# The rows of an expert's chunk: loaded in 64-feature pieces and transposed in 32x32 blocks on VectorE in place of TensorE

### What is the reference?

```
x = x + attention(layernorm(x))        # differential attention over the 8 heads of one token
x = x + experts(layernorm(x))

def experts(xf):                       # xf: 8192 x 256
    weights, idx = top_k(softmax(xf @ w_gate), 2)       # 8 experts, 2 per token
    # each expert has 1024 places; a token beyond them is dropped
    exp_x[flat_e, pos] += xf[tok]                       # 8 x 1024 x 256
    a, g = split(exp_x @ c_fc[e])                       # 256 -> 2 x 384
    h = silu(a) * g
    exp_out = h @ c_proj[e]                             # 384 -> 256
    out[token] = sum over the token's 2 places of weight * exp_out
```

### What was edited?

The chunk's features are no longer loaded as whole rows. SP issues four DMAs for a chunk, one for each 64 features: DMA `a` puts features 64a to 64a+63 of all 512 places on partitions 32a to 32a+31, 32 places on the partitions and 16 groups of places along the row (`x_blk`). A fifth DMA loads the last 8 columns of the rows (`meta`, the old layout). VectorE then transposes `x_blk` in blocks of 32x32 into `x_sq` in SBUF, with two instructions, one for the even and one for the odd features of each piece. So partition p holds features 2p and 2p+1, and the rows of `c_fc` are loaded in the same order (`(p k)` in place of `(k p)`). TensorE's `take_in` goes; `take_in_first` for chunk 0 stays and picks features in the new order. `x_hi` and `x_lo` read `x_sq` in place of PSUM, except for chunk 0. VectorE's `take_in` stands at the beginning of its step, ahead of gate 0. `e_tok` gets four buffers: VectorE waits for the additions of chunk `n-4`.

```diff
@@ buffers
-        e_tok = [sb(f"e_tok{b}", [P, CB], I32) for b in two]
+        e_tok = [sb(f"e_tok{b}", [P, CB], I32) for b in range(TOKS)]
-        xe = [sb(f"xe{b}", [P, CB, ROW]) for b in two]
+        xe0 = sb("xe0", [P, CB, ROW])
+        x_blk = [sb(f"x_blk{b}", [P, TB, 2 * SQ]) for b in two]
+        x_sq = [sb(f"x_sq{b}", [P, 2, CB * P]) for b in two]
+        meta = [sb(f"meta{b}", [P, CB, ROW - E]) for b in two]
@@
+        def features(n, b, k):
+
+            return p2_xT[k] if isinstance(n, int) and n == 0 else x_sq[b][:, k, :]
@@ SP
-                sp.dma_start(w1[e][:, :, :], c_fc[e].rearrange("(k p) f -> p k f", p=P)).then_inc(e_loaded[e], 16)
+                sp.dma_start(w1[e][:, :, :], c_fc[e].rearrange("(p k) f -> p k f", p=P)).then_inc(e_loaded[e], 16)
...
+            by_chunk = table.rearrange("(n t s) w -> n s t w", t=TB, s=SQ)
+            meta_by_chunk = table[:, E:].rearrange("(n b p) w -> n p b w", b=CB, p=P)
+
             def load_chunk(n, b):
-                past(sp, xe_transposed, n, 2, 2)
+                if not isinstance(n, int) or n > 2:
+                    past(sp, xe_transposed, n, 2, 2)
                 past(sp, hit_ready, n, 2)
                 past(sp, wsel_ready, n, 2)
                 past(sp, toks_ready, n, 2)
-                src = table.rearrange("(n b p) w -> n p b w", b=CB, p=P)
-                s = src[n] if isinstance(n, int) else src[bass.ds(n, 1)].rearrange("n p b w -> (n p) b w")
-                sp.dma_start(xe[b][:, :, :], s).then_inc(xe_loaded[b], 16)
+                src = by_chunk[n] if isinstance(n, int) else by_chunk[bass.ds(n, 1)].rearrange("n s t w -> (n s) t w")
+                for a in range(NQ):
+                    sp.dma_start(x_blk[b][a * SQ:(a + 1) * SQ, :, :], src[:, :, a * 2 * SQ:(a + 1) * 2 * SQ]).then_inc(blk_loaded[b], 16)
+                mt = meta_by_chunk[n] if isinstance(n, int) else meta_by_chunk[bass.ds(n, 1)].rearrange("n p b w -> (n p) b w")
+                sp.dma_start(meta[b][:, :, :], mt).then_inc(meta_loaded[b], 16)
@@ ScalarE, input_high
-                    nc.scalar.copy(x_hi[b][:, k, :], p2_xT[k]).then_inc(x_hi_ready, 1)
+                    nc.scalar.copy(x_hi[b][:, k, :], features(n, b, k)).then_inc(x_hi_ready, 1)
@@ TensorE
-            def take_in(n, b):
...
-                    if j == 0 and chunk_live(m, 0):
-                        if isinstance(m, int) and m == 0:
-                            take_in_first()
-                        else:
-                            take_in(m, b0)
+                    if j == 0 and isinstance(m, int) and m == 0:
+                        take_in_first()
@@ VectorE, slot_terms
+                    dve.wait_ge(meta_loaded[b], (n - b) * 8 + 16 * b)
...
-                if not isinstance(n, int) or n >= 2:
-                    dve.wait_ge(y_added[b], (n - b) * (8 * CB))
-                nc.vector.tensor_copy(e_tok[b][:, :], xe[b][:, :, COL_TOK]).then_inc(toks_ready, 1)
+                if not isinstance(n, int) or n >= TOKS:
+                    dve.wait_ge(y_added[b], (n - b) * (8 * CB) - 16 * CB)
+                nc.vector.tensor_copy(e_tok[v][:, :], facts[:, :, COL_TOK - E]).then_inc(toks_ready, 1)
+
+            def take_in(n, b):
+
+                dve.wait_ge(blk_loaded[b], (n - b) * (8 * NQ) + 16 * NQ * b)
+                past(dve, x_hi_ready, n, 2, 2)
+                past(dve, x_lo_ready, n, 2, 2)
+                if isinstance(n, int) and n == 1:
+                    dve.wait_ge(xe_transposed, 2)
+                blocks = x_blk[b][:, :, :].rearrange("p t (f k) -> p k t f", k=2)
+                for k in range(2):
+                    nc.vector.transpose(x_sq[b][:, k, :].rearrange("p (t f) -> p t f", f=SQ), blocks[:, k, :, :]).then_inc(xe_transposed, 1)
@@ VectorE, input_low
-                    nc.vector.tensor_tensor(x_lo[b][:, k, :], p2_xT[k], x_hi[b][:, k, :], ALU.subtract).then_inc(x_lo_ready, 1)
+                    past(dve, xe_transposed, n * 2 + k)
+                    nc.vector.tensor_tensor(x_lo[b][:, k, :], features(n, b, k), x_hi[b][:, k, :], ALU.subtract).then_inc(x_lo_ready, 1)
@@ VectorE, chunk_step
+                if chunk_live(m, 0) and not (isinstance(m, int) and m == 0):
+                    take_in(m, b0)
                 for j in range(NHT):
```

More of the change, by code:

```diff
@@ L54, in build_block @@
     SLOTS = NEXP * CAP
+    SQ = 32
+    TB = CB * P // SQ
+    NQ = P // SQ
+    TOKS = 2 * NCH
     x_rows = x.rearrange("b s e -> (b s) e")
@@ L207, in build_block @@
         e_loaded = [sem(f"e_loaded{b}") for b in two]
-        xe_loaded = [sem(f"xe_loaded{b}") for b in two]
-        xe_part = [sem(f"xe_part{q}") for q in range(CB - 1)]
+        blk_loaded = [sem(f"blk_loaded{b}") for b in two]
+        meta_loaded = [sem(f"meta_loaded{b}") for b in two]
+        xe_part = [sem(f"xe_part{q}") for q in range(CB)]
         w_hi_ready, w_lo_ready = sem("w_hi_ready"), sem("w_lo_ready")
@@ L365, in load_expert @@
                 past(sp, w_lo_ready, e, 2, 2)
-                s1 = c_fc[bass.ds(e, 1)].rearrange("a (k p) f -> p (a k) f", p=P)
-                s2 = c_proj[bass.ds(e, 1)].rearrange("a (k p) f -> p (a k) f", p=P)
+                s1 = c_fc[bass.ds(e, 1)].rearrange("a (p k) f -> p (a k) f", p=P)
                 sp.dma_start(w1[b][:, :, :], s1).then_inc(e_loaded[b], 16)
+                s2 = c_proj[bass.ds(e, 1)].rearrange("a (k p) n -> p (a k) n", p=P)
                 sp.dma_start(w2[b][:, :, :], s2).then_inc(e_loaded[b], 16)
@@ L490, in add_chunk @@
                     pool.indirect_dma_start(
-                        out=out, out_offset=bass.IndirectOffsetOnAxis(ap=e_tok[n % 2][:, k:k + 1], axis=0),
+                        out=out, out_offset=bass.IndirectOffsetOnAxis(ap=e_tok[n % TOKS][:, k:k + 1], axis=0),
                         in_=y_sb[n % 2][:, k, :], in_offset=None, compute_op=ALU.add,
@@ L949, in take_in_first @@
             def take_in_first():
+                by_part = xe0[:, :, 0:E].rearrange("p q (f k) -> p q k f", k=2)
                 for q in range(CB):
-                    pe.wait_ge(xe_part[q] if q < CB - 1 else xe_loaded[0], 16)
+                    pe.wait_ge(xe_part[q], 16)
                     for k in range(2):
-                        last = nc.tensor.transpose(p2_xT[k][:, q * P:(q + 1) * P], xe[0][:, q, k * P:(k + 1) * P], ident[:, :])
+                        last = nc.tensor.transpose(p2_xT[k][:, q * P:(q + 1) * P], by_part[:, q, k, :], ident[:, :])
                         if q == CB - 1:
                             last.then_inc(xe_transposed, 1)
-            def take_in(n, b):
[L959 to L964, removed]
             def first_layer(n, b, j, q, wb):
@@ L1331, in _, with slot_terms @@
             weights_low(nc.vector, 0)
-            def slot_terms(n, b, e):
-                dve.wait_ge(xe_loaded[b], (n - b) * 8 + 16)
+            def slot_terms(n, b, v, e):
                 if isinstance(n, int) and n == 0:
-                    for q in range(CB - 1):
+                    for q in range(CB):
                         dve.wait_ge(xe_part[q], 16)
+                    facts = xe0[:, :, E:]
+                else:
+                    dve.wait_ge(meta_loaded[b], (n - b) * 8 + 16 * b)
+                    facts = meta[b]
                 number = eiota[:, e:e + 1] if isinstance(e, int) else eiota[:, bass.ds(e, 1)]
-                nc.vector.tensor_scalar(e_hit[b][:, :, :], xe[b][:, :, COL_EXP:COL_EXP + 2], number, None, ALU.is_equal).then_inc(hit_ready, 1)
+                nc.vector.tensor_scalar(e_hit[b][:, :, :], facts[:, :, COL_EXP - E:COL_EXP - E + 2], number, None, ALU.is_equal).then_inc(hit_ready, 1)
                 past(dve, hit_ready, n)
-                nc.vector.tensor_tensor(e_w2[b][:, :, :], e_hit[b][:, :, :], xe[b][:, :, COL_W:COL_W + 2], ALU.mult).then_inc(wsel_ready, 1)
+                nc.vector.tensor_tensor(e_w2[b][:, :, :], e_hit[b][:, :, :], facts[:, :, COL_W - E:COL_W - E + 2], ALU.mult).then_inc(wsel_ready, 1)
                 past(dve, wsel_ready, n)
```

4 lines of the change are left out of this document (2 added, 2 removed).

### What did one profiled run look like?

The page is one execution under the profiler, slowest core; times in us unless marked ns, Lnnn a source line. Parts: engine busy times, 40 slices in busy tenths (PEclk is TensorE's granted clock), DMA queues, the critical chain, the costliest instruction groups (busy, mean ns, idle before and its releaser), DMA issues. The chain is left out here.

```text
span 679.4 us, 13126 instructions
## 1 busy us (share of the span) xinstructions
PE 642.6 (95%) x3750; PEld 522.9 (77%) x3750; DVE 526.8 (78%) x1181; ACT 490.8 (72%) x1703; POOL 512.2 (75%) x300
## 2 busy tenths in 40 slices
PE   8799999999999999999999998199999999999992
PEld 5478778778778777777777776188898889889892
DVE  4999999999999999999999998424455445464540
ACT  2689988998998998998998989525555465455441
POOL 4666699889989989889989888715567576585663
PEclk9999999999999999999999999689999999999996
DMA  6991122222232232121111011133555664765353
GB/s 201 343 357 62 48 97 78 80 100 75 80 103 73 80 103 70 56 73 32 33 32 33 1 32 33 33 97 111 86 137 109 132 147 65 171 141 77 63 57 38
DMA packets 57886, 63.46 MB, mean 93 GB/s; under 512 B 7497, under 2 KB 53678, under 8 KB 57824
## 3 DMA queue, kind: packets, MB, share of 16 engines
q1 hardware_dynamic: 42176, 45.39, 20.9%
q0 software_dynamic: 15360, 17.08, 14.7%
q10 hardware_dynamic: 288, 0.27, 0.1%
HBM read 27.57 MB, written 43.78 MB: 105 GB/s over the span
## 5 line engine op out<-in xcount | busy, mean ns | idle before, releaser
L236 POOL TENSOR_TENSOR v_prod<-w_att,v_sb 128x2048 f32<-128x2048 f32 x62 | 233.5, 3766 | 27.4 <-DVE w_att L1146 21.6
L464 POOL DMA_INDIRECT slot_table<-rows,g_slot x128 | 130.4, 1019 | 31.5 <-issue 30.3
L1106 DVE TENSOR_TENSOR qk_prod<-bank_qk,k_sb 128x2048 f32<-128x2048 f32 x64 | 146.2, 2285 | 1.9 <-ACT k_sb L539 1.9
L1113 DVE TENSOR_REDUCE bank_s<-qk_prod 128x128 f32<-128x2048 f32 x64 | 146.7, 2292 | 0.1
L490 POOL DMA_INDIRECT out_dram<-y_sb,e_tok x64 | 99.4, 1554 | 62.0 <-ACT y_sb L747 43.8
L873 PE MATMUL bank_a<-ident,v_prod 128*128 128x128 f32 x1024 | 122.3, 273 | 2.7 <-POOL v_prod L236 2.6
L873 PEld LDWEIGHTS bank_a<-ident,v_prod 128*128 128x128 f32 x1024 | 115.6, 141 | 10.5 <-POOL v_prod L236 3.2
L850 PE MATMUL bank_qk<-wqkv,xT 128*128 128x512 f32 x256 | 121.7, 598 | 0.1
L850 PEld LDWEIGHTS bank_qk<-wqkv,xT 128*128 128x128 f32 x256 | 47.3, 189 | 34.7 <-issue 30.6
L861 PE MATMUL bank_v<-wqkv,xT 128*128 128x265 f32 x256 | 67.9, 388 | 1.9 <-ACT v_sb L575 1.9
L896 PE MATMUL bank_wo<-wo_s,aT_n 128*128 128x265 f32 x256 | 68.0, 387 | 0.2 <-DVE aT_n L1154 0.2
(11 more groups left out here) (220 smaller groups left out, 1454.5 us busy)
## 6 DMA issues: line engine op xcount, KB each, us to landing
slot_table<-fill SPq DMA_DIRECT2D x8, 1056.0 KB, 12.7
out_dram<-x_ring SPq DMA_DIRECT2D x16, 512.0 KB
xe<-slot_table SPq DMA_DIRECT2D x15, 528.0 KB, 3.8
x_ring<-in_L_attn_x_dram SPq DMA_DIRECT2D x15, 512.0 KB, 3.7
w<-in_L_ffn_c_fc_dram SPq DMA_DIRECT2D x8, 768.0 KB, 5.5
w<-in_L_ffn_c_proj_dram SPq DMA_DIRECT2D x8, 384.0 KB, 6.0
slot_table<-rows,g_slot POOLq DMA_INDIRECT x128, 2.5
out_dram<-fill SPq DMA_DIRECT2D x1, 1024.0 KB, 13.5
```

Source lines behind the costliest of these rows:

```text
L236: eng.tensor_tensor(v_prod[b][:, :, :].rearrange("p m (n e) -> p m n e", n=H), w_att[b][:, :, :].rearrange("p n m -> p m n").unsqueeze(3). ...
L464: pool.indirect_dma_start(out=table, out_offset=bass.IndirectOffsetOnAxis(ap=g_slot[g % SLOT_BUFS][:, j, k:k + 1], axis=0), in_=rows[:, r, ...
L1106: nc.vector.tensor_tensor(qk_prod[b][:, :].rearrange("p (n m f) -> p n m f", n=H, m=H), q4, k4, ALU.mult).then_inc(qk_multiplied, 1)
L1113: nc.vector.tensor_reduce(scores[b].rearrange("p (c s) -> p s c", c=2), qk_prod[b][:, :].rearrange("p (s c d) -> p s c d", c=2, d=D), AX_X ...
```

### What were the times without the change?

| | |
|---|---|
| median of 3 runs | 681.57 us (680.98 to 683.08) |
| span of the profiled execution, first to last instruction | 679.4 us |
| first stage, up to TensorE's warm-up for the second | about 441 us |
| second stage, from the first matmul of the first layer (452.33) | 227 us |
| TensorE / VectorE / ScalarE / GpSimd busy, whole span | 642.6 / 526.8 / 490.8 / 512.2 us |
| DMA of the 16 engines | 63.46 MB, mean 93 GB/s |

### What did the forecast say?

TensorE was taken as the second stage's bound, its transposes unhidden. Span 679.4 - 13.2 = 666.2 us, with all other terms 0, plus 2.2 from span to run median gave 668.4 us, range 666.4 to 676.0.

### Did it help?

New time over old: 0.9895, so faster.

The changed kernel takes 674.07 us (673.66 to 674.49 in four runs), against 681.28 for the kernel before (680.64 to 683.08): a ratio of 0.9895, interval 0.9879 to 0.991. The forecast was 668.4, from 666.4 to 676.0: faster, as foretold, by 7.2 us instead of 13.2. The profiled execution took 673.87 us with a span of 671.8, 7.6 less than before.

A forecast was written before the change was run, and what follows sets the result against it.

The forecast's parts named there:

- TensorE: Second stage: removing eight transposes, 0.88 us per chunk, from 15 chunks saves 13.2 us, at the low end 11.9.
- the new period: TensorE's time per chunk in the second stage, forecast to go from 13.38 to 12.50 us.
- the list of what TensorE needs: VectorE's results that TensorE's tiles need: gate 0 forecast 4.3 us early, gate 1 1.4 us early.
- three tiles and a second layer are 12.48 us: TensorE's matmul time per chunk: first-layer tiles of 2.72 us each and a second layer of 4.32.
- VectorE, load, start: Transposes 0.70 us each, load of 46 us engine time landing after 6.4, chunk 1's later first load: all cost 0.
- Four buffers: VectorE's waits for additions, 25.8 us in total, go; nothing gained on TensorE, but it pays for VectorE's transposes.
- Rival 1: GpSimd's low-weight subtractions hold VectorE out in seven even steps: 669 to 687 us, mostly near 673; chance 0.12.
- Rival 2: DMA engines become the bound if each load piece takes 61 ns: 16.0 us per chunk, 721 us; chance 0.11.
- Rival 3: Transposes gone, but TensorE waits elsewhere as long, load, transposes and `x_hi` 0.9 us late per chunk: 681; chance 0.04.
- the forecast's own 666.5 to 670: Range of total time in us if the forecast case itself holds, with chance 0.73.
- The wider range: Total time 666.4 to 676.0 us, holding the forecast and most of Rival 1, a little over 8 in 10.

The follow-up runs named there:

- `h_hi` first: The changed kernel with the second layer's `h_hi` products first and `h_lo` products last, its `h_lo` wait after six matmuls: 669.79 us, 0.9836.
- the filler: The changed kernel with three more 128x128 fp32 matmuls before each second layer, results unread: 678.60 us, 0.9965 of the kernel before.
- `h_hi` first with 320: The kernel with `h_hi` products first, plus 320 unused bytes per partition before `x_hi` and 64 before `h_hi`: 666.88 us, 0.9798 of the kernel before.

### Why was the prediction right and wrong?

**TensorE: the mechanism right, two terms missing.** The transposes came off the path whole: up to the first second layer 1.76 us of them went, and the 0.29 that came back there are four slower tiles (0.21) and a wait (0.08). But two terms of the new period were wrong, so 13 periods gave 5.7 us and not 11.4.

First, the list of what TensorE needs: "Tile 2 needs gate 0; the next chunk's tile 0 needs its `x_hi`, its `x_lo` and gate 1." It left out the second layer's own need, the last `h_lo` of its chunk, made one tile earlier. Its chain of silu, gate, `h_hi` and `h_lo` takes 0.61 + 0.70 + 0.63 + 0.70 us and the hand-overs between them, 2.73 in all from the tile's end (473.78) to that of `h_lo` (476.51), about as long as the one tile in between (2.80). Before, the transposes stood in between as well, so the wait was not in the trace. That was cover, and the prediction counted it as cost alone. The wait took 0.04 to 0.08 before the second layer and 0.24 to 0.27 in its first half: 0.3 us per chunk, some 4 us, shown by `h_hi` first (4.3 us) and by the filler (0.30 per chunk).

Second, "three tiles and a second layer are 12.48 us" took durations over as if they were constants of the matmul. A tile went from 2.72 to 2.80, a second layer from 4.32 to 4.24 without the wait: 3 x 2.80 + 4.24 = 12.64, the period with `h_hi` first, is 0.14 more than 12.50, 2 us in all. Unused bytes bring 2.73 back. Together that is 0.30 + 0.14 = 0.44, and 12.94 misses 12.50 by 0.44.

**VectorE, load, start: right.** 0.69 us for 0.70, 47 us of engine time for 46, a DMA share of 0.38 + 0.35 = 0.73 between 500 and 620 us for 0.72 by the sum, and nothing of it on the path. The Trainium skill, "DMA: Bandwidth & Descriptors", section "Specifications", wants 512 B or more for line rate. The direction agrees: by the estimate of 20.8 ns the 256-byte pieces ran at 256 / 20.8 = 12.3 bytes per ns and engine, those of 1056 at 1056 / 61 = 17.3. It did not matter here.

**Four buffers: the words right, their weight missed.** "Nothing is gained on TensorE, which never waited" holds for that part alone. "It pays for the transposes on VectorE" was said without a price; the price is 22 us, and without this part the change is 15 us slower than before. The prediction read the wait of 25.8 us as time of VectorE that is set free, and the experiment's expectation read it as a delay with some 4 us of slack behind it. Neither saw the ring: copy, transposes, `x_hi`, `y_sb`, additions, copy.

**The rivals.** Rival 1's hold-up is there (2.40 us at most for one `x_lo` in the changed kernel) and covered, as its own sum said; it costs as soon as gate 1 is wanted earlier. That the rows of the kernel before show such a thing once was too few: six of its copies of token numbers were held up as well (last section). Rival 2 did not come, nor with twice the pieces. Rival 3 named the right kind, a wait elsewhere, with the wrong place and three times the size. The 674.07 lies outside the forecast's own 666.5 to 670, which had 0.73. The wider range held it because rival 1's losses were in it, not for the reason that came true: that was luck.

### What carries over to other kernels?

Before work is taken off the bound engine, list for the instruction that will follow the gap what it waits for, and how late the last of it comes: work that is removed may have been covering a latency. Follow each wait on a DMA round until it meets itself; if it does, its turn has to be compared with the new period, not with slack. And where a result comes in two parts, use first the part that is ready first: that cost a new order of products and a wait moved behind six matmuls, and gave 4.3 us.

### What did the runs show of the hardware?

**The place of `x` in SBUF sets the pitch of the first layer.** Twelve 128x512 matmuls took, by where `x_hi` and `x_lo` begin modulo 256 bytes: at 192, 2.72 to 2.73 us, and 2.75 right behind a second layer (the kernel before, the changed one with 64 bytes, `h_hi` first with 320); at 0, 2.75 to 2.77 (two kernels); at 64, 2.78 to 2.80 (the two with four buffers of token numbers in the kernel before); at 128, 2.79 to 2.82 (the changed kernel and five made from it without such bytes). The weights began at 192 in all, so whether the place itself or its distance to the weights counts stays open. A second layer took 4.32 with `h` at 192, 4.27 to 4.32 at 64, 4.24 at 128, and 4.10 or 4.24 at 0; in the changed kernel two of fourteen had a second half of 2.04 with `h` at 128. What decides that last step was not found.

**A wait that ends just in time still costs.** In the changed kernel `h_lo` was there 0.07 us before the weights were loaded, and the second layer lost 0.3: its first weights were not loaded beside the matmuls ahead. With `h_hi` first they were, and the 0.3 was gone.

**GpSimd holds up a copy too, but not the transposes.** The copy of token numbers, one SBUF input and 16 bytes per partition, took 3.17 us beside GpSimd's subtractions with two buffers, until 0.03 us after their end. The kernel before has it as well, behind the waits of the earlier trace rows:

```profile
626.88 2.61 DVE L1347 CAST e_tok<-xe 128x4 int32<-128x4 f32 x1 [1.09 <-DMA out_dram<-y_sb,e_tok]
```

Six such copies took 1.40 to 2.82 us instead of 0.17. Each began after a pair of GpSimd's subtractions had begun and ended 3.53 to 3.56 us after the pair's start; the first of a pair takes 3.51. The changed kernel's 30 transposes, SBUF to SBUF, took 0.72 us at most, though two of them ran from 542.37 to 543.67, inside a subtraction of GpSimd from 542.03 to 545.57. Which property of the copy makes it wait, no run here tells.
